# A graph network kernel: the first norm of all node units moved out of the front part, with another spread of ticks over the stages

### What is the reference?

```python
edge_index = jnp.stack([src, dst])
h = jnp.maximum(_layernorm(x, axis=-1), 0.0)
x = x + _L0_gnn_ref(h, edge_attr_32, src, dst, ...)    # edge attention: softmax over each target's edges,
                                                       # weighted sum of messages, relu
h = jnp.maximum(_layernorm(x, axis=-1), 0.0)
x = x + _L1_gnn_ref(h, src, dst, fc_w, fc_b)           # degree-normed sum of h[src] @ fc, + h
h = jnp.maximum(_layernorm(x, axis=-1), 0.0)
x = x + _L2_gnn_ref(h, edge_index, W1, b1, W2, b2)     # two convolutions with self loops, + h
h = jnp.maximum(_layernorm(x, axis=-1), 0.0)
x = x + _L3_gnn_ref(h, edge_index, W1, b1, W2, b2)     # two convolutions with self loops, relu(. + h)
return x
```

### Which lines change?

No unit's first norm is made in the front part any more; every node unit makes it in its own tick, and loads its rows from `x`. The buffers, loads, stores and instructions of the front part's unit norms go, and with them the copy in HBM. The spread of the ticks changes, counted from the table:

| ticks in | A | B | C | D | E | F before its last group | beside the scatters |
|---|---|---|---|---|---|---|---|
| before | 22 | 13 | 24 | 13 | 24 | 16 | 18 |
| after | 22 | 9 | 24 | 9 | 24 | 19 | 23 |

```diff
-SHARE = dict(A=1.0, B=0.5, C=1.0, D=0.5, E=1.0, F=0.8)
+SHARE = dict(A=1.0, B=0.36, C=1.0, D=0.36, E=1.0, F=0.9)
 GAP = dict(A=0, B=2, C=2, D=2, E=2, F=0)
-CLEAR = (16, 19, 21, 23, GROUPS - 1)
-QUIET = dict(A=3, B=3, C=3, D=3, E=3, F=4)
+CLEAR = (13, 16, 18, 20, 22, 23, GROUPS - 1)
+QUIET = dict(A=3, B=5, C=3, D=5, E=3, F=4)
...
-AHEAD = [t for (st, g), ticks in zip(ORDER, TICKS_OF) for t in ticks if st in "BD" and LOCALS <= t < UNITS]
-AHEAD = AHEAD[:len(AHEAD) // 2 * 2]
...
 def own_norm(t):
-    return LOCALS <= t < UNITS and t not in AHEAD
+    return LOCALS <= t < UNITS
...
             @block.sync     # front part; load_units and keep_units go with their calls
-                def load_units(g):
-                    ...
-                        sp.dma_start(unit_rows(xu[:, g % 3, j * W:j * W + W]),
-                                     A["x"][first:first + UR, :].rearrange("(p r) f -> p r f", r=UR // P)) \
-                            .then_inc(s["u_in"][g % 3], 16)
-                def keep_units(g):
-                    sp.wait_ge(s["u_x2"], g + 1)
-                    sp.dma_start(D["nx"][:, 2 * g * W:2 * g * W + 2 * W], xu[:, g % 3, :]).then_inc(s["u_kept"][g % 3], 16)
...
             @block.scalar   # front part
-                def unit_squares(g):
-                    act.wait_ge(s["ucent"], g + 1)
-                    act.activation(usq[:, :], ucent[:, :], ACT.Square).then_inc(s["usq"], 1)
-                def unit_deviations(g):
-                    ...
...
             @block.vector   # front part
-                def unit_center(g):
-                    x = unit_rows(xu[:, g % 3, :])
-                    v.wait_ge(s["u_in"][g % 3], 32 * (g // 3 + 1))
-                    v.tensor_reduce(umean[:, :], x, AX.X, ALU.add).then_inc(s["umean"], 1)
-                    v.wait_ge(s["umean"], g + 1)
-                    v.scalar_tensor_tensor(unit_rows(ucent[:, :]), unit_wide(umean), -1.0 / F, x, ALU.mult, ALU.add) \
-                        .then_inc(s["ucent"], 1)
-                def unit_variance(g):
-                    v.wait_ge(s["usq"], g + 1)
-                    v.tensor_reduce(uvar[:, :], unit_rows(usq[:, :]), AX.X, ALU.add).then_inc(s["uvar"], 1)
-                def unit_normalise(g):
-                    ...
-                    v.scalar_tensor_tensor(c, c, 0.0, unit_wide(ufactor), ALU.max, ALU.mult).then_inc(s["uh"], 1)
-                    v.wait_ge(s["uh"], g + 1)
-                    v.tensor_tensor(xu[:, g % 3, :], xu[:, g % 3, :], ucent[:, :], ALU.add).then_inc(s["u_x2"], 1)
...
 def node_sync(K, nd, sp):   # load(u)
-        elif u in AHEAD:
-            at = AHEAD.index(u) * W
-            sp.dma_start(nd.x_in[:, u % 3, :], D["nx"][:, at:at + W]).then_inc(s["loaded"][u % 3], 16)
```

More of the change, by code:

```diff
@@ L181, in build @@
             same=dram("same_rows", (2, HE), U8), so=dram("so_rows", (2, HE)), f2=dram("f2_rows", (2, HE)),
-            att=dram("att_rows", (2, HE)), lx=dram("source_rows", (P, COLS)), nx=dram("node_rows_2", (P, len(AHEAD) * W)),
+            att=dram("att_rows", (2, HE)), lx=dram("source_rows", (P, COLS)),
             slots=[dram(f"slot_rows{i}", (2 * P, COLS)) for i in range(5)],
@@ L556, in front_phase @@
     nc, A, C, D, bank = K["nc"], K["A"], K["C"], K["D"], K["bank"]
-    n, un = GROUPS, len(AHEAD) // 2
+    n = GROUPS
     R, RH, XR = 4, 16, XRING
@@ L573, in front_phase @@
         x2 = sb("x2", [P, 2, W])
-        xu, ucent, usq = sb("xu", [P, 3, 2 * W]), sb("ucent", [P, 2 * W]), sb("usq", [P, 2 * W])
-        uvar, ulnv, urstd = (sb(a, [P, 16]) for a in ("uvar", "ulnv", "urstd"))
-        mean, factor, umean, ufactor = (bank[5][:, 16 * i:16 * i + 16] for i in range(4))
+        mean, factor = (bank[5][:, 16 * i:16 * i + 16] for i in range(2))
         edge, logit = sb("edge", [P, 2, W // 2]), sb("logit", [2, 2, W])
@@ L580, in front_phase @@
                  "mean cent squared var lnv rstd factor hh h1_t hd_t e_t h1T hdT e0T e1T msg logits msg_out logit_out klog:2 "
-                 "u_in:3 u_kept:3 umean ucent usq uvar ulnv urstd ufactor uh u_x2 reach")
+                 "reach")
         s.update(H["landed"])
@@ L603, in landed @@
             return 16 * sum(tiles(j) for j in range(g + 1) if j % XR == g % XR)
[L605 to L609, removed]
         def counts(g):
@@ L676, in _ @@
                 load_edges(0)
-                load_units(0)
-                load_units(1)
                 for t in range(n + 2):
@@ L685, in _ @@
                         keep_h(t - 1)
[L686 to L689, removed]
                     if t == last_count + 1:
@@ L699, in _ @@
                     sp.wait_ge(s["kxd"][k], times)
-                for k in range(3):
-                    sp.wait_ge(s["u_kept"][k], (un - k + 2) // 3 * 16)
                 for k in range(2):
@@ L828, in deviations @@
                     act.activation(square[:, 0:w], cent[:, 0:w], ACT.Square).then_inc(s["squared"], 1)
-                    if g < un:
-                        unit_squares(g)
                     act.wait_ge(s["var"], g + 1)
@@ L874, in _ @@
                         hot_d(c)
-                    if t < un:
-                        unit_deviations(t)
                     if t > 0:
@@ L960, in _ @@
                         edge_half(t - 1)
[L961 to L964, removed]
                     if t < n:
@@ L970, in _ @@
                         normalise(t)
-                    if t < un:
-                        unit_variance(t)
                     if t == last_count:
```

### What does the profiler show before the change?

One profiled execution on the slowest core, in us unless ns is written; L12 is line 12 of the kernel. 1 busy time (PEld: TensorE's weight loads), 2 busy tenths in 40 slices (PEclk: granted clock), 3 DMA queues, 4 the chain that ended last, 5 costly groups with the idle time before them and its releaser, 6 DMA issues.

```text
span 2427.1 us, 26441 instructions
## 1 busy us (share of the span) xinstructions
PE 1817.5 (75%) x6414; PEld 886.4 (37%) x6414; DVE 1857.5 (77%) x3047; ACT 1381.2 (57%) x3108; POOL 1781.1 (73%) x1776
## 2 busy tenths in 40 slices
PE   3888888874998377768999776668999788879700
PEld 1433433322444134334444333334444344434300
DVE  6999976646888578887999578778999689978400
ACT  2766776632887144446888434447888556538500
POOL 6777777776777777747777577757777577777776
PEclk9999999985999599989999788879999899979855
DMA  3344322224777345434444365554444445532100
GB/s 71 90 123 127 107 72 72 72 76 126 227 241 227 94 152 165 130 108 112 124 127 129 91 177 172 168 169 118 126 125 129 117 129 146 145 105 87 57 22 20
DMA packets 220667, 295.96 MB, mean 122 GB/s; under 512 B 78637, under 2 KB 84906, under 8 KB 220389
## 3 DMA queue, kind: packets, MB, share of 16 engines
q1 hardware_dynamic: 164068, 243.35, 30.9%
q0 software_dynamic: 56448, 50.92, 11.5%
HBM read 152.99 MB, written 141.77 MB: 121 GB/s over the span
## 4 chain that ended last, share of the span: by engine, by line
POOL 34%; issue 16%; DVE 13%; PE 6%; ACT 5%; DMA 1%; DVEq 0%; POOLq 0%; SPq 0%; ACTq 0%
POOL mn_ring L538 26%; POOL out_dram L1919 8%; PE bank L1208 3%; DVE node_h L1418 3%; DVE mn_total L1597 2%; DVE node_x L1442 1%; ACT node_std L1321 1%; DMA mn_ring<-slot_rows,addr_i 1%; DVE node_h L1463 1%; DVE mn_ring L1582 1%; DVE node_mean L1425 1%; ACT node_square L1337 1%; DVE mn_scaled L1613 1%; PE bank L1202 1%; ACT node_std L1316 1%
## 5 line engine op out<-in xcount | busy, mean ns | idle before, releaser
L538 POOL DMA_INDIRECT mn_ring<-slot_rows,addr_i x980 | 972.9, 993 | 373.5 <-issue 295.3
L1208 PE MATMUL bank<-node_x,center 128*128 128x512 f32 x492 | 252.3, 627 | 81.1 <-DVE node_h L1418 77.7
L1217 PE MATMUL bank<-node_h,wconv 128*128 128x512 f32 x492 | 272.2, 637 | 0.0
L1212 PE MATMUL bank<-node_square,mean 128*128 128x512 f32 x492 | 266.2, 624 | 3.7 <-ACT node_std L1316 2.9
L538 POOL DMA_INDIRECT found<-node_table,look_i x196 | 209.9, 1071 | 75.5 <-issue 63.4
L1337 ACT ACTIVATE node_square<-bank 128x512 f32<-128x512 f32 x246 | 145.6, 592 | 209.9 <-PE bank L1208 209.9
L1919 POOL DMA_INDIRECT out_dram<-keep,scat_i x196 | 199.7, 1019 | 62.4 <-issue 62.4
L538 POOL DMA_INDIRECT xin<-in_x_dram,src_i x192 | 194.5, 1013 | 64.3 <-issue 57.6
L1222 PE MATMUL bank<-node_act,wconv 128*128 128x512 f32 x442 | 235.8, 617 | 4.2 <-ACT node_act L1331 4.2
L538 POOL DMA_INDIRECT xin<-in_x_dram,dst_i x192 | 193.8, 1009 | 58.5 <-issue 58.5
L1331 ACT ACTIVATE node_act<-bank,bias 128x512 f32<-128x512 f32 x246 | 170.5, 693 | 98.8 <-PE bank L1217 98.7
(11 more groups left out here) (345 smaller groups left out, 3894.9 us busy)
## 6 DMA issues: line engine op xcount, KB each, us to landing
out_dram<-node_rows SPq DMA_DIRECT2D x98, 256.0 KB
mn_rin<-res SPq DMA_DIRECT2D x96, 256.0 KB, 3.8
slot_rows<-node_rows SPq DMA_DIRECT2D x96, 256.0 KB
slot_rows<-keep SPq DMA_DIRECT2D x96, 256.0 KB, 2.2
mn_fcol<-f_rows SPq DMA_DIRECT2D x192, 128.0 KB
node_x_in<-in_x_dram SPq DMA_DIRECT2D x76, 256.0 KB
res<-mn_x SPq DMA_DIRECT2D x72, 256.0 KB, 2.9
mn_ring<-slot_rows,addr_i POOLq DMA_INDIRECT x980
```

The costliest lines, as they stand in the source:

```text
L538: return eng.indirect_dma_start(out=dest, out_offset=None, in_=table, in_offset=bass.IndirectOffsetOnAxis(ap=index, axis=0))
L1208: pe.matmul(bank[i][:, :], C["center"][:, :], src, start=True, stop=True).then_inc(s["centered"][i], 1)
L1212: pe.matmul(bank[4][:, :], C["mean"][:, :], nd.square[:, i - 1, :], start=True, stop=True) \
L1217: pe.matmul(bank[5 if i == 2 else 1][:, :], C["wconv"][:, 2 * i - 4, :], nd.h[i][:, u % 2, :], start=True, stop=True) \
```

### What were the times without the change?

| what | value |
|---|---|
| time, median of 3 runs | 2426.99 us (2426.62 to 2428.52) |
| the profiled execution's span | 2427.1 us |
| busy over the span: PE, DVE, ACT, POOL | 1817.5, 1857.5, 1381.2, 1781.1 us |
| bytes moved by DMA | 295.96 MB, mean 122 GB/s |
| share of the chain that ended last: POOL, issue, DVE, PE, ACT | 34%, 16%, 13%, 6%, 5% |
| DVE busy of 50 us, from 150 us and from 350 us | 48.15 and 33.70 us |
| DMA from 150 us and from 350 us | 118 and 79 GB/s |
| PE, DVE, ACT busy of 50 us, from 2250 us and from 2300 us | 39.42, 25.19, 28.08 us and 0, 0, 0 us |

### What was expected?

GpSimd's queue of indirect DMAs was taken to set the pace. From 2427 us, 10 us came off for the front and 2.5 us were added for the scatters at the end, giving about 2420 us, range 2409 to 2430.

### What happened to the run time?

About level: a run takes 0.28% less time than it did.

The kernel after takes 2419.45 us (median of 15 runs, 2415.49 to 2423.15), the kernel before in the same rounds 2426.57 us (15 runs, 2421.77 to 2429.94). The ratio is 0.9972, 95% interval 0.9965 to 0.9979: about 7 us faster. The profiled execution of after has a span of 2421.0 us.

What follows compares the result with a forecast made beforehand.

Steps and rivals of the forecast that it cites:

- The front's term: Front part: without unit norms some 165 gathers each have a pitch 0.06 us shorter, so the front ends about 10 us earlier.
- Putting the norms back is hidden by the gathers: Second and fourth stage: gathers hide the work of the ticks (13 become 9) and the norms put back into them.
- The longer quiet: Stage ends: the drain already starts from a gather that has just landed, so more groups without ticks bring nothing.
- The sixth stage: With 19 ticks for 16, its first 21 groups take 228 us against 214 us for gathers; the four-group ring (41 us) holds that.
- The rival in which its rows reach the scatters 14 us late: Sixth stage's lag is not absorbed, giving about 2434 us; slower by over 0.2% was given 0.11.
- The tail's term: Scatters at the end: five more ticks put 27 more scatters under the slower pace, 0.095 us each, 2.5 us more.

### Why was the prediction right, and where a step was off?

**The whole.** 2420 us was forecast and 2419.45 us measured. That the sum fits to 0.6 us is in part luck: its terms are not known that well, as the traces below show.

**The main cause.** In the kernel before, the front part made the first norms of 22 units of 1024 nodes ("unit norms") on VectorE, beside gathers of GpSimd that set its pace. The change gains because these gathers are no longer held up by that arithmetic. The gathers of source rows fell from 1057 to 992 ns from 100 to 300 us, and the second stage starts 9.8 us earlier (800.9 for 810.7 us). With the unit norms' loads and stores kept and only their arithmetic left out, the kernel took 2417.46 us against 2425.3 us; with the arithmetic kept and nearly all transfers left out, 2427.19 us. One instruction does most of it, the addition of x and its normalised rows, whose two inputs both lie in SBUF: with it alone left out the kernel took 2420.93 us against 2428.27 us, and the second stage starts at 802.3 us, 8.4 of the 9.8 us. Its 11 executions each held a gather for 0.72 us, 7.9 us in all.

**The front's term: right in size, blind in mechanism.** I set it at 10 us, from the gathers' pace while unit norms ran and after them; it measured 9.8 us between the two traces. Over all kernels the second stage starts at 810.7, 808.1 and 808.0 us with the arithmetic and at 800.9, 799.6 and 798.6 us without it, so the gain lies between 7.1 and 12.1 us, 9.2 us between the means. I did not say what slowed the gathers. That VectorE was busy for 190 of 200 us there was no cause by itself: without the addition it was still busy for 180 us, and most of the gain was there. Nor does the addition cost this much wherever it stands: with it alone kept, started 0.11 to 0.22 us behind a gather's start in 7 of 11 cases, the second stage starts at 801.9 us.

**"Putting the norms back is hidden by the gathers": true for this spread alone.** A tick is one step of the pipeline that computes all node units beside the stages; after the change a node unit's first norm is made in its own tick. The stages from the second to the last kept their length (1346.5 for 1346.4 us, each in one trace; four other kernels with the old ticks there took 1344.3 to 1347.4 us). But with the new front and the old spread of ticks (13 each in the second and fourth stage, not 9) the kernel took 2443.64 us, ratio 1.0079: a group with a tick and its norm took 14.9 us and one without 8.0 us, 11.45 us on average, and the second stage grew by 21.0 us, the fourth by 7.2 us. With the new spread the chain in the second stage leaves the gathers at 934 us and runs through VectorE, ScalarE and TensorE for some 130 us, so that room is all but used: three groups with one tick take 31.3 us, 10.4 us each, and the stage takes 281.3 us for 279.5 us. My sentence named no such limit. The fewer ticks in these stages are what the change needs, though they gain nothing: with the old front they gave 2427.52 us against 2425.3 us.

**The longer quiet: right.** The last groups of the second and fourth stage without ticks became 5 for 3, which I said would bring nothing. The wait of the gathers at the end of the second stage went from 23.7 to 26.1 us, at the end of the fourth from 22.1 to 22.5 us.

**The sixth stage: right.** I had its lag held by the ring of four groups that the gathers fill ahead. With 19 ticks for 16 before its last group it takes 251.6 us for 253.2 us. The rival in which its rows reach the scatters 14 us late fell.

**The tail's term: mis-sized.** I had 2.5 us for five more ticks beside the scatters of the end; it measured 3.6 us (264.4 for 260.8 us), and again 264.4 us with the new spread and the old front. I priced 27 more scatters at the mean surcharge of a scatter beside ticks, 0.095 us. The timelines show that it is no general slowing: it falls on single scatters, those that start beside an addition of two SBUF inputs. In the kernel after (start us, us, engine, line, operation, output and inputs):

```profile
2199.02 0.69 DVE L1357 TENSOR_TENSOR node_res<-node_x,node_h 128x512 f32<-128x512 f32 x1
2199.08 1.49 POOL L1840 DMA_INDIRECT out_dram<-keep,scat_i  x1 [0.30 <-issue]
...
2204.36 0.69 DVE L1387 TENSOR_TENSOR node_x_in<-node_x_in,node_h 128x512 f32<-128x512 f32 x1
2204.73 1.17 POOL L1840 DMA_INDIRECT out_dram<-keep,scat_i  x1 [0.31 <-issue]
...
2207.53 1.49 POOL L1840 DMA_INDIRECT out_dram<-keep,scat_i  x1 [0.30 <-issue]
```

A scatter alone takes 0.98 us. One that starts 0.06 us into the first addition takes 0.51 us more, one that starts 0.37 us into the second 0.19 us more, and both come once a tick, every 8.45 us. The first addition lengthened 9 scatters before (4.6 us in all) and 14 after (7.1 us), the second 10 (1.9 us) and 15 (2.7 us). All that the scatters take beyond 0.98 us adds up to 7.2 us before and 11.0 us after, 3.8 us more, which accounts for the 3.6 us. So one of the five ticks costs about 0.7 us, and I had 0.5 us. No run left these additions out.

### What carries over to other kernels?

Where a queue of GpSimd's indirect DMAs is the critical path, look at the length of single gathers beside VectorE's instructions, not at VectorE's busy share: here an addition with two SBUF inputs lengthened a gather that started during it by nearly all that the addition had left, and one that had started before it not at all. Work off such a path is not free if it is of that kind, and its price changes with its start. When work is moved into a stage that hides it, add up a group's work in its new form against the group's gathers: here 11.45 us a group against about 10.4 us for its gathers lost 21 us in one stage and 7 us in another, and 10.4 us lost no more than 2 us.

### What did the runs show of the hardware?

**A gather that starts during a VectorE addition of two SBUF operands takes longer by nearly all that the addition has left.** With 0.84 us of the addition left, the gather took 1.66 us instead of 0.94; with 0.76 us left (the last addition of the kernel that kept it alone), 1.58 us. In both cases the gather grew by the rest of the addition less 0.12 us. A gather that had started 0.20 us ahead of the addition took 0.95 us, and one beside an instruction with an input in PSUM 0.94 us. A scatter of the end that started 0.06 us into an addition of 0.69 us took 1.49 us instead of 0.98 us. The Trainium skill, page "SBUF — State Buffer", section "Who interferes with whom", says that a VectorE instruction with two SBUF inputs contends with a GpSimd instruction that reads SBUF; the trace agrees, since a gather takes its index from a tile in SBUF (`src_i`). The same section infers that the making of descriptors is not held by such an addition; these records do not part the reading of the index from the making of descriptors, and what they show is that the gather as a whole grew by 0.72 us.

**The addition is not the only instruction that lengthens gathers.** The front's comparisons in fp16, 128x784 and 0.42 us each, do it too, in the kernel before:

```profile
134.71 0.42 DVE L889 TENSOR_SCALAR fr_d_lo<-iota_f,dlo 128x784 f16<-128x784 f16 x1
134.78 1.30 POOL L538 DMA_INDIRECT xin<-in_x_dram,dst_i  x1 [0.30 <-issue]
```

They are the larger part of why the gathers of source rows in the kernel after still take 992 ns on average from 100 to 300 us, and not the 0.94 us of an undisturbed one. They stand in both kernels; without the 11 unit additions, what the gathers of the first 300 us take beyond 0.95 us is 11.5 us before and 11.0 us after.

**A lower clock of TensorE without a visible cost.** With fewer ticks in B the mean granted clock from 811 to 1060 us fell from 0.88 to 0.75 of 2.4 GHz, a mean over its levels of 1.2 and 2.4 GHz, and in D, from 1380 to 1600 us, from 0.84 to 0.74. TensorE was busy for 174.6 of 249 us in that stretch of B, 183.0 us before, and for 133.6 of 220 us in that of D, 154.2 us before. B takes 281.3 us for 279.5 us and D 280.0 us for 281.5 us, nothing in sum. No run changed the clock alone.
